# A tile table turned by TensorE instead of through memory, and list transfers grouped otherwise

## The edit

The table no longer goes to memory and back. Its five fields stay float32; TensorE transposes their ten columns of 128 into PSUM rows on partition 0, and VectorE copies them to the table as integers, in three copies, ahead of the wait for the loaded lists. The ring field is masked ahead of the transposes. The words `room` and `iters` are made after the table has been handed to TensorE. In the one round that has late lists and no next pair, the cuts at which GpSimd's 24 transfers are split become 8, 11, 19, 22 in place of 8, 11, 13, 17.

```diff
@@ -1002,7 +1002,6 @@
         cnti = s.sb("cnti", [P, E], I32)
         ff = s.sb("ff", [P, FIELDS, 2])
         opp = s.sb("opp", [P, 2], I32)
-        fi = s.sb("fi", [P, FIELDS, 2], I32)
         row_no = s.sb("row_no", [P, 1])
         dummyf = s.sb("dummyf", [P, 1])
         row_neg = s.sb("row_neg", [P, 1])
@@ -1111,13 +1110,16 @@
         cols_act = s.sem("cols_act")
         list_pe = s.sem("list_pe")
         lists_in = s.sem("lists_in")
-        tab_back = s.sem("tab_back")
+        turned = s.sem("turned")
         merged = s.sem("merged")
         ready = s.sem("ready")
-        table_out = s.sem("table_out")
         dve_own = s.sem("dve_own")
         pool_own = s.sem("pool_own")
         act_own = s.sem("act_own")
+
+        def row_of(q):
+
+            return ring[q // 2][0:1, q % 2 * ENTRIES:(q % 2 + 1) * ENTRIES]
 
         uses = ring_order()
         place = {use: u for u, use in enumerate(uses)}
@@ -1190,14 +1192,7 @@
                 for n in range(2):
                     sp.wait_ge(scat[n], (PAIRS - n) // 2 * 3 * TOPK * 16)
                 sp.dma_start(lists[:, 0:SLOT_COLS], a["slots"].rearrange("(p c) o -> p (c o)", p=P)).then_inc(lists_in, 16)
-                sp.wait_ge(ready, 1)
-                with nc.allow_non_contiguous_dma("words of the tile table"):
-                    for q in range(FIELDS):
-                        sp.dma_start(a["tab"][q:q + 1, :].rearrange("o (a p) -> p (o a)", p=P), fi[:, q]).then_inc(table_out, 16)
-                sp.wait_ge(table_out, 16 * FIELDS)
-                sp.dma_start(tile_tab, a["tab"].rearrange("(o q) t -> o q t", o=1)).then_inc(tab_back, 16)
-                sp.wait_ge(tab_back, 16)
-                sp.wait_ge(merged, 1)
+                sp.wait_ge(merged, 2)
                 sp.wait_ge(h_out, PAIRS * 96)
                 sp.wait_ge(x2_out, PAIRS * 96)
                 sp.wait_ge(w_out, PAIRS * 96)
@@ -1274,7 +1269,7 @@
                     n, r, w = i + 1, i - 1, i - 2
 
 
-                    cuts = (0, 5, 12, 16, 3 * TOPK) if pairs(n) else (8, 11, 13, 17, 3 * TOPK)
+                    cuts = (0, 5, 12, 16, 3 * TOPK) if pairs(n) else (8, 11, 19, 22, 3 * TOPK)
                     if pairs(i):
                         gate_y(i, 0)
                         if pairs(n):
@@ -1660,6 +1655,11 @@
                     for q in range(TOPK):
                         last = mm(q_list[:, j], row_hot[:, j * TOPK + q], col_hot[:, j * TOPK + q], start=q == 0, stop=q == TOPK - 1)
                 last.then_inc(list_pe, 1)
+                pe.wait_ge(ready, 1)
+                for q in range(FIELDS):
+                    for h in range(2):
+                        last = tr(row_of(q)[:, h * P:(h + 1) * P], ff[:, q, h:h + 1], ident[:])
+                last.then_inc(turned, 1)
 
             @block.vector
             def _(dve):
@@ -1920,10 +1920,14 @@
                     own.wait()
                     own.step(v.tensor_tensor(added, added, q_list, ALU.add))
                     own.mark(v.tensor_reduce(fresh, added.rearrange("p j c -> p c j"), AX.X, ALU.add))
+                    dve.wait_ge(turned, 1)
+                    for b in range(0, FIELDS, 2):
+                        w = min(2, FIELDS - b)
+                        own.mark(v.tensor_copy(tile_tab[:, b:b + w], ring[b // 2][0:1, 0:w * ENTRIES].rearrange("o (q t) -> o q t", q=w)))
                     dve.wait_ge(lists_in, 16)
                     own.step(v.tensor_tensor(kept, lists[:, 0:E * EXP_TILES].rearrange("p (e t) -> p e t", t=EXP_TILES), held, ALU.mult))
                     own.step(v.tensor_reduce(prior.rearrange("p (e t) -> p e t", t=LATE)[:, :, 0], kept, AX.X, ALU.add))
-                    v.tensor_tensor(lists[:, SLOT_COLS:LIST_COLS], fresh, prior, ALU.add).then_inc(merged, 1)
+                    v.tensor_tensor(lists[:, SLOT_COLS:LIST_COLS], fresh, prior, ALU.add).then_inc(merged, 2)
 
                 def tile_table():
                     hots = 0
@@ -1974,19 +1978,17 @@
                     step(v.tensor_scalar(oppf[:], oppf[:], -1.0, 16.0, ALU.add, ALU.mult))
                     step(v.tensor_scalar(ff[:, F_ADD], oppf[:], 0.0, None, ALU.max))
                     step(v.tensor_scalar(ff[:, F_W], ef[:], 1.0, float(16 * W_DMAS), ALU.add, ALU.mult))
-                    step(v.tensor_copy(ff[:, F_RING], ef[:]))
                     step(v.tensor_scalar(ff[:, F_CW], ef[:], float(D), None, ALU.add))
-                    step(v.tensor_copy(fi[:], ff[:]))
-                    step(v.tensor_scalar(fi[:, F_RING], fi[:, F_RING], W_RING - 1, None, ALU.bitwise_and))
-
+                    step(v.tensor_copy(opp[:], ef[:]))
+                    step(v.tensor_scalar(opp[:], opp[:], W_RING - 1, None, ALU.bitwise_and))
+                    v.tensor_copy(ff[:, F_RING], opp[:]).then_inc(ready, 1)
                     step(v.memset(thf[:, 0:W_RING], 0.0))
                     step(v.tensor_scalar(thf[:, W_RING:E], end[0:1, 0:E - W_RING], 1.0, None, ALU.add))
                     step(v.tensor_copy(thr[:], thf[:]))
                     step(v.tensor_scalar(itf[:], end[0:1, E - 1:E], float(STEPS - 1), None, ALU.add))
                     step(v.tensor_copy(iters[:], itf[:]))
-                    v.tensor_scalar(iters[:], iters[:], STEPS.bit_length() - 1, None, ALU.arith_shift_right).then_inc(ready, 1)
+                    step(v.tensor_scalar(iters[:], iters[:], STEPS.bit_length() - 1, None, ALU.arith_shift_right))
                     assert hots == TOPK + 6
-                    dve.wait_ge(ready, 1)
 
                 conv(0, 0)
                 conv(0, 1)
@@ -2304,7 +2306,6 @@
     scratch("cum", (2, NH, SEQ))
     scratch("xg", (ROWS, XW))
     scratch("slots", (P * SLOT_COLS, 1), I32)
-    scratch("tab", (FIELDS, ENTRIES), I32)
     with (nc.sbuf_tensor("macc", [P, E], BF16) as macc, nc.sbuf_tensor("room", [1, E], I32) as thr,
           nc.sbuf_tensor("iters", [1, 1], I32) as iters, nc.sbuf_tensor("win_sb", [P, KD, PROJ], FP32) as win):
```

## The program it belongs to

```python
router_probs = jax.nn.softmax(x @ gate_weight.T)                 # 32 experts
router_top_value, router_indices = jax.lax.top_k(router_probs, 8)
...                                                              # some choices move to a similar expert
combine = jnp.sum(jax.nn.one_hot(rerouted_indices, E) * routing_weights[..., None], axis=1)
def expert_step(y, params):
    wgu, wd, cw = params
    g, u = jnp.split(x @ wgu.T, 2, axis=-1)
    y = y + (silu(g) * u) @ wd.T * cw[:, None]
    return (y, None)
```

## Baseline

| | |
|---|---|
| time, median of 3 | 1600.22 us |
| the profiled execution: time, span of the profile | 1603.71 us, 1602.0 us |
| busy share of PE, DVE, ACT, POOL | 90%, 60%, 45%, 56% |
| GpSimd's last list transfer of the layer ends | 954.51 us |
| VectorE writes the table's integers (L1979, L1980), until | 954.71 us |
| SyncE issues the five stores of the table, from | 956.02 us |
| first work of the experts' block | 969.88 us |
| first matmul of an expert | 978.52 us |

### Its profile

The page is one execution under the profiler, slowest core; times in us unless marked ns, Lnnn a source line. Parts: engine busy times, 40 slices in busy tenths (PEclk is TensorE's granted clock), DMA queues, the critical chain, the costliest instruction groups (busy, mean ns, idle before and its releaser), DMA issues. The chain is left out here.

```text
span 1602.0 us, 41714 instructions
## 1 busy us (share of the span) xinstructions
PE 1434.1 (90%) x13963; PEld 1006.2 (63%) x13964; DVE 956.0 (60%) x2616; ACT 715.4 (45%) x1658; POOL 904.1 (56%) x1065
## 2 busy tenths in 40 slices
PE   7899989767999999999998816999999999999997
PEld 6888888365685766757574413655656666565564
DVE  7786866256579898898886582433434333333443
ACT  3444444055858768586681112323333333333332
POOL 7777876011222778787777663454555555545554
PEclk9999999876999999999995757999999999999999
DMA  7021000261453533635331105777677677777765
GB/s 246 4 76 43 4 17 4 62 217 65 121 159 101 167 107 116 161 91 156 95 87 42 40 14 175 166 176 185 133 190 169 165 172 164 178 183 162 169 111 94
DMA packets 103380, 191.67 MB, mean 120 GB/s; under 512 B 37880, under 2 KB 57632, under 8 KB 98513
## 3 DMA queue, kind: packets, MB, share of 16 engines
q0 software_dynamic: 36224, 88.24, 25.6%
q1 hardware_dynamic: 67024, 101.61, 21.2%
HBM read 139.97 MB, written 49.83 MB: 118 GB/s over the span
## 5 line engine op out<-in xcount | busy, mean ns | idle before, releaser
L2140 POOL DMA_INDIRECT out_h<-moe_yy,moe_idx_s x121 | 190.8, 1577 | 261.4 <-DVE moe_idx_s L2200 120.2
L2278 PE MATMUL moe_ps_gu<-moe_wgu,moe_xt 128*128 x960 | 333.3, 491 | 0.0
L2278 PEld LDWEIGHTS moe_ps_gu<-moe_wgu,moe_xt 128*128 128x128 f32 x960 | 174.1, 191 | 97.1 <-issue 1.8
L1266 POOL DMA_INDIRECT scratch_slots<-lay_toki,lay_slot x168 | 194.8, 1159 | 49.9 <-issue 49.9
L2178 ACT ACTIVATE moe_sl<-moe_ps_gu 128x192 f32<-128x192 f32 x120 | 39.6, 330 | 364.4 <-PE moe_ps_gu L2278 364.4
L1704 DVE SCALAR_TENSOR_TENSOR lay_xa<-lay_ring,head_cw,lay_xa 128x378 f32<-128x378 f32 (+5 forms) x240 | 133.3, 604 | 69.0 <-ACT lay_xa L1331 67.1
L1551 PE MATMUL lay_ring<-head_wout,lay_yb 128*128 128x512 f32 x384 | 171.3, 600 | 3.5 <-POOL lay_yb L1238 3.3
L1467 PE MATMUL lay_ring<-lay_xnt,win_sb 128*128 128x128 f32 (+2 forms) x1152 | 162.0, 286 | 0.9 <-ACT lay_xnt L1363 0.7
L437 PE MATMUL tok_ps<-tok_w 64*64 64x128 f32 (+6 forms) x2304 | 152.3, 282 | 11.4 <-issue 5.1
L2134 POOL DMA_INDIRECT moe_xg<-scratch_xg,moe_idx_g x123 | 130.6, 1062 | 44.9 <-issue 27.5
L590 DVE COPY tok_w<-tok_ps 64x256 f32<-64x256 f32 x320 | 135.2, 423 | 33.9 <-PE tok_ps L449 20.7
(11 more groups left out here) (355 smaller groups left out, 2846.5 us busy)
## 6 DMA issues: line engine op xcount, KB each, us to landing
lay_m<-scratch_cum SPq DMA_DIRECT2D x16, 1536.0 KB, 8.6
moe_wgu<-in_wgu SPq DMA_DIRECT2D x32, 768.0 KB, 5.7
moe_wd<-in_wd SPq DMA_DIRECT2D x32, 384.0 KB, 7.6
out_h<-lay_hres SPq DMA_DIRECT2D x48, 128.0 KB
scratch_xg<-lay_x SPq DMA_DIRECT2D x48, 128.0 KB
win_sb<-in_win SPq DMA_DIRECT2D x1, 4384.0 KB, 15.1
lay_m<-scratch_cum SPq DMA_DIRECT2D x16, 256.0 KB, 12.2
scratch_slots<-lay_toki,lay_slot POOLq DMA_INDIRECT x168
```

Of the source, the lines that this page charges most:

```text
L1266: pool.indirect_dma_start(out=a["slots"], out_offset=bass.IndirectOffsetOnAxis(ap=slot[i % 2][:, j, k:k + 1], axis=0), in_=toki[i % 2][:, ...
L2140: pool.indirect_dma_start(out=a["out"], out_offset=bass.IndirectOffsetOnAxis(ap=idx_s[n][:, 0:1], axis=0), in_=yy[n][:], in_offset=None, b ...
L2278: last = mm(ps_gu[b][:], xt[b][:, t], wgu[:, bass.ds(r * KD + t, 1)].rearrange("p o n -> p (o n)"), start=t == 0, stop=t == KD - 1)
```

## Timing with the edit

New time over old: 0.9934, so faster.

The changed kernel took 1591.62 us, the median of 5 runs (1589.12 to 1594.53), beside 1603.62 us for the kernel before, the median of 5 runs (1600.05 to 1606.3), among them the three behind the 1600.22 us above. The ratio is 0.9934, 95% interval 0.9912 to 0.9957: by it 10.6 us less, between 6.9 and 14.1 (the two medians lie 12.0 us apart). The profiled execution took 1591.11 us, with a span of 1589.4 us.

The account below looks back on a forecast made before the run. The table's trip through memory was taken to bound the block's end; merged at 961.02 + 1.8 - 0.87 = 961.95, experts start at 962.85 instead of 969.88, 7.0 us less, giving 1593.2 us, range 1590.0 to 1596.5.

Parts of the forecast that it names:

- the table's trip through memory: At the layer's hand-over to the experts: five scattered stores and a load back, landing at 968.96 us, set the block's end.
- The new work: At the hand-over: ten transposes, 2.7 us, ready about when VectorE asks; three table copies, 1.8 us, on the path.
- The list wait: Regrouping puts six transfers (7.7 us) before the power; last lists land 5 to 6 us earlier, ending VectorE's 0.87 us wait.
- The hand-over itself: From the table load's landing at 968.96 us to the experts' start at 969.88 us: 0.9 us.
- The strongest counter-case: Before the power, six added transfers overrun 903.2 us; routing starts some 8 us late: 1602 us; chance of slower 0.03.
- The sum: At the hand-over: merge at 961.02 + 1.8 - 0.87 = 961.95 us, experts at 962.85 instead of 969.88: 7.0 us less.

## Looking back

### Why the prediction was right, and which terms were off

**What bound the hand-over.** The prediction said that the table's trip through memory (five stores and a load back), not the merged list, set the end of the layer's block. The runs show it. They are compared over one stretch, from the VectorE instruction that writes the last routing marks to the first work of the experts' block: 31.92 us before, 23.31 us after. With the transposes in place and the trip still made and waited for, into words that nobody reads, the stretch was 30.80 us, and the time 1600.67 us in place of 1591.62 us. So the wait for the trip is the main cause of the gain: 7.49 us of the 8.61 us. With the transposes put in and the list transfers grouped as before, the stretch fell by 7.83 us (31.92 to 24.09 us), and the kernel took 0.9957 of the time before (0.9932 to 0.9981).

**Why the trip was long.** The five stores of 1 KB each took a median of 8.5 us from issue to landing, by the transfers of the table's scratch in the kernel before (issue: ns min/median/max, first and last start):

```profile
L1196 SPq DMA_DIRECT2D scratch_tab<-lay_fi x5: 433/469/712, 956.0 to 958.0; - x5
...
DMA to landing us min/median/max: 6.4/8.5/9.1
```

SyncE waited 8.3 us for them before it could issue the load back (us in total, times, longest):

```profile
SPq L1198 <- DMA scratch_tab<-lay_fi: 8.3, 1, 8.3
```

In the same part of that kernel the load of the lists, 384.5 KB, landed in 3.1 us; earlier in it, eight stores of 24 KB in rows of 192 words, issued by SyncE too, landed in a median of 1.7 us. Each store writes one word here and one there: a partition holds two words of a field, and they go 128 words apart in memory. The page of the profile counts 103,380 packets before and 102,017 after, and 1,362 of the difference of 1,363 are packets under 512 B; the stores wrote 1,280 words. The Trainium skill, in "DMA: Bandwidth & Descriptors", "Rules for kernel authors", says that a strided last dimension becomes one descriptor per element; the packet counts agree with it to within 82. The queue ahead of the stores was not the reason: with the lists' load 4.52 us ahead, in place of 0.37 us, the trip to the load back took 11.21 us, against 11.08.

Nor did the words take that long to move. Windows of the kernel before (start and end, busy time of PE, PEld, DVE, ACT and POOL, then the granted clock, the share of the DMA engines and GB/s):

```profile
959.00:961.00 2.00, 0.00 (x0) 0.00 (x0) 1.93 (x3) 0.00 (x0) 0.00 (x0) 0.50 0.07 1
961.00:963.00 2.00, 0.00 (x0) 0.00 (x0) 0.02 (x1) 0.00 (x0) 0.00 (x0) 0.50 0.00 0
...
965.00:967.00 2.00, 0.00 (x0) 0.00 (x0) 0.00 (x0) 0.00 (x0) 0.00 (x0) 0.50 0.00 0
```

The profile records no packet at all between 960 and 967 us. So of the 11.08 us from the first store to the load back, some 7 us passed after the last packet, while SyncE still waited for the stores to land. What the chip does in them, and whether the count of words sets their length, stays open: no run changes the layout of the stores alone.

**The new work.** Ten transposes were put at 2.7 us, and three copies at 1.8 us on the path. They took 2.29 us, hidden as predicted behind VectorE's list sums, and 1.60 us, of which 1.44 us lay on the path.

**The list wait: the step that missed.** The prediction credited the regrouping of the list transfers with the end of VectorE's wait of 0.87 us for the lists. The lists' load was issued 5.2 us earlier, counted from the routing marks (12.51 us after them, against 17.69), but the regrouping wasn't what removed that wait: with the transfers grouped as before, the three copies filled the time, and VectorE went from them to the lists with no wait. What the regrouping did give was not in the sum. Before the change, three small VectorE instructions of the table fell on list transfers of GpSimd and took 0.42 to 0.44 us in place of 0.17 us; with the transfers over by then, nearly 0.8 us went. With the transposes in place, the stretch with and without the regrouping differs by 0.78 us (23.31 and 24.09 us). Alone, with the trip in place, the regrouping shortened the stretch by 1.10 us and moved the time by nothing that can be measured: 1.0004 (0.9978 to 1.003).

**The hand-over itself** was put at 0.9 us, from the trip's landing to the experts' first work. Now that the merge comes last, it took 0.51 us from the merge's end to that work (960.11 to 960.62), 0.4 us less.

**The strongest counter-case**, that the six added transfers delay the power, did not come: they fitted with 0.87 us to spare, in an idle time that was 8.81 us before, and with 1.07 and 2.15 us in the two other profiles that have the regrouping.

**The sum.** It came to 7.0 us; the traces show 8.61 us for the stretch. The 1.6 us between them are the three quick instructions (0.78), the hand-over (0.4), the copies (1.44 us on the path in place of 1.8) and a few hundredths elsewhere. The median of 1591.62 us lies 1.6 us under the forecast of 1593.2 us and inside its range. That it comes so close is in part luck: the forecast was counted from 1600.22 us, the median of 3 runs, and 25 later runs of the kernel before went from 1591.39 to 1607.87 us. The measured 6.9 to 14.1 us hold a saving of 7.0 us and one of 8.61 us alike; only the stretch tells them apart. The spans of the two profiled executions differ by 12.6 us; the 4.0 us beyond the stretch (0.65 ahead of the marks, 3.34 in the experts' block) are no larger than what executions of the same expert work show among themselves: 624.38 to 634.10 us in five profiles.

### What to carry to other kernels

Where a stage can't begin before a small table is back from memory, don't judge the trip by its bytes: 5 KB stored as single words cost over 13 us here from the first store to the next block, 7 us of it with no packet under way, and an idle TensorE turned the same words in 2.29 us, with 1.60 us of copies. When two changes are made at once, ask which of them removes a wait: here the copies and the earlier lists each ended VectorE's wait of 0.87 us alone, so it counts only once. To judge a change of half a per cent in a long program, measure the stretch that it touches from a mark that it doesn't, since whole executions of one kernel differ by more: 25 of the kernel before by up to 16.5 us.

### What the runs showed that was not expected

Small VectorE instructions (128 x 2 words, in one case 128 x 10) took 0.42 to 0.44 us when they started 0.53 to 0.54 us into an indirect transfer of GpSimd, in six cases: three in the kernel before, three in the kernel with the transposes and the transfers grouped as before. In the changed kernel, where no transfer ran by then, such instructions took 0.17 us. All six end within 0.01 us of the end of the transfer beside them (before, 951.53 + 0.42 = 951.95 us, and the transfer at 950.99 + 0.97 = 951.96): they look held until it ends, which cost VectorE some 0.26 us each time. Not every instruction is held. In the kernel before, one with two tensor inputs (128 x 12 words, 933.72 us) that started 0.58 us into a transfer kept its 0.18 us, and so did one with a single input at the same point (932.44 us, 0.17 us). The Trainium skill, in "GPSIMD Engine Reference", "Key points", says that GpSimd shares its SBUF interfaces with VectorE and names contention with VectorE instructions in a two-port mode or with two SBUF inputs. The instructions held here have one tensor input, so the second doesn't account for them; no record shows in which mode they ran, so the first stays possible and isn't shown.

TensorE's shorter idle time did not make the first expert's matmuls reliably faster. Windows of the changed kernel, with the same columns as those above:

```profile
957.00:966.90 9.90, 0.00 (x0) 0.00 (x0) 3.98 (x10) 0.00 (x0) 3.41 (x5) 0.50 0.48 153
966.90:969.20 2.30, 1.50 (x6) 1.14 (x7) 0.31 (x2) 1.10 (x2) 0.22 (x1) 0.50 0.93 330
969.20:974.00 4.80, 4.80 (x14) 2.84 (x13) 0.42 (x1) 0.99 (x2) 1.01 (x1) 0.63 0.72 253
974.00:979.00 5.00, 5.00 (x25) 3.17 (x24) 2.09 (x7) 1.43 (x4) 1.62 (x1) 1.00 0.64 237
```

The granted clock is 0.50, the lower of its two levels (1.2 GHz), until the first expert's matmuls are under way, and 1.00 (2.4 GHz) in the window after them. The first group of eight took 5.33 us before, where TensorE had stood idle for 25.27 us ahead of the experts' block's first transposes, and 4.48 us in the changed kernel, after 11.34 us. But it took 4.79 us after 11.42 us idle with the transposes alone, 4.60 us after 18.82 us with the transposes and the trip, and 4.19 us after 24.54 us with the regrouping alone: in one profile of each, the length of the idle time doesn't order them, and what does is left open.
